# Convolution mixing and routed feed-forward: paired product layout, later sums and turns, x rows loaded a step ahead

**Profile.** The page is one execution under the profiler, slowest core; times in us unless marked ns, Lnnn a source line. Parts: engine busy times, 40 slices in busy tenths (PEclk is TensorE's granted clock), DMA queues, the critical chain, the costliest instruction groups (busy, mean ns, idle before and its releaser), DMA issues.

```text
span 15245.2 us, 197610 instructions
## 1 busy us (share of the span) xinstructions
PE 14289.3 (94%) x67488; PEld 11857.7 (78%) x67489; DVE 5359.1 (35%) x5312; ACT 3085.2 (20%) x4072; POOL 4221.1 (28%) x4357
## 2 busy tenths in 40 slices
PE   7777777769999999999999999999999999999999
PEld 6666666558888888888888888788888888888887
DVE  6656666631221222212212122323112112545544
ACT  3323333211111112211212122312111111111111
POOL 5556666521111111111111111111111111333333
PEclk9888888879999999999999999999999999999999
DMA  3454434331221222212212222423112111665666
GB/s 100 82 82 81 83 82 82 67 74 58 74 76 58 75 75 106 92 58 75 97 68 78 72 90 92 148 74 107 71 59 75 58 60 50 210 208 199 209 208 200
DMA packets 482743, 1491.05 MB, mean 98 GB/s; under 512 B 87745, under 2 KB 87873, under 8 KB 482450
## 3 DMA queue, kind: packets, MB, share of 16 engines
q0 software_dynamic: 286720, 890.00, 17.4%
q1 hardware_dynamic: 177938, 531.68, 13.7%
q10 hardware_dynamic: 17920, 67.12, 1.1%
HBM read 1083.97 MB, written 421.38 MB: 99 GB/s over the span
## 4 chain that ended last, share of the span: by engine, by line
PE 78%; DMA 0%; DVE 0%; issue 0%; ACT 0%; DVEq 0%; ACTq 0%; SPq 0%; POOLq 0%; POOL 0%
PE gps L1255 24%; PE ups L1255 24%; PE yps L1255 24%; PE xps L1262 4%; PE hps L1295 2%; DVE wlo L1183 0%; DMA raw<-in_L_ffn_w_up_dram 0%; ACT whi L1121 0%; DMA xg<-xnd,idx 0%; DVE yrow L1209 0%; DMA picked<-yd,gidx 0%; ACTq L1003 0%; DVEq L1003 0%; DVE xlo L1183 0%; DVE hlo L1183 0%
## 5 line engine op out<-in xcount | busy, mean ns | idle before, releaser
L1100 POOL DMA_INDIRECT yd<-yrow,yidx x544 | 575.8, 1058 | 7815.1 <-DVE yrow L1233 7815.1
L1219 DVE TENSOR_TENSOR hb<-hb,ups 128x512 f32<-128x512 f32 x672 | 461.8, 687 | 6190.9 <-ACT hb L1140 6190.9
L1255 PE MATMUL gps<-whi,xhi 128*128 128x512 f32 x5376 | 2156.0, 401 | 34.5 <-DVE wlo L1183 30.9
L1255 PE MATMUL ups<-whi,xlo 128*128 128x512 f32 x5376 | 2115.6, 394 | 0.0
L1255 PE MATMUL gps<-wlo,xhi 128*128 128x512 f32 x5376 | 2113.9, 393 | 0.0
L1255 PE MATMUL ups<-whi,xhi 128*128 128x512 f32 x5376 | 2110.8, 393 | 0.0
L1255 PE MATMUL gps<-whi,xlo 128*128 128x512 f32 x5376 | 2110.6, 393 | 0.0
L1255 PE MATMUL ups<-wlo,xhi 128*128 128x512 f32 x5376 | 2092.6, 389 | 0.0
L1140 ACT ACTIVATE hb<-gps 128x512 f32<-128x512 f32 x672 | 402.5, 599 | 6727.3 <-PE ups L1255 6717.1
L1255 PE MATMUL yps<-whi,hhi 128*128 128x512 f32 x5376 | 1726.7, 402 | 4.5 <-DVE hlo L1183 4.5
L1255 PE MATMUL yps<-wlo,hhi 128*128 128x512 f32 x5376 | 1674.7, 393 | 0.0
(11 more groups left out here) (165 smaller groups left out, 18316.3 us busy)
## 6 DMA issues: line engine op xcount, KB each, us to landing
raw<-in_L_ffn_w_gate_dram SPq DMA_DIRECT2D x128, 512.0 KB
raw<-in_L_ffn_w_up_dram SPq DMA_DIRECT2D x128, 512.0 KB
raw<-in_L_ffn_w_down_dram SPq DMA_DIRECT2D x64, 1024.0 KB
kT<-in_ctx_dram SPq DMA_DIRECT2D x64, 704.0 KB, 10.7
xin<-in_x_dram SPq DMA_DIRECT2D x64, 512.0 KB
thi<-kph SPq DMA_DIRECT2D x64, 512.0 KB, 6.8
tlo<-kpl SPq DMA_DIRECT2D x64, 512.0 KB, 8.4
xres<-in_x_dram SPq DMA_DIRECT2D x64, 512.0 KB
```

What stands on the lines that cost most here:

```text
L1100: pool.indirect_dma_start(out=yd, in_=yrow[i][:, :], in_offset=None, out_offset=bass.IndirectOffsetOnAxis(ap=yidx[i][:, 0:1], axis=0), bou ...
L1219: dve.tensor_tensor(hb[:, :], hb[:, :], ups[:, :], ALU.mult).then_inc(h_done, 1)
L1255: ins = pe.matmul(ps, rows, w[:, chunk, i * 512:(i + 1) * 512], start=first and n == 0, stop=last_one and n == 2)
```

**Timings so far.**

| what | before |
|---|---|
| median time of 3 executions | 15187.83 us |
| the profiled execution's own time | 15246.89 us |
| its span | 15245.2 us |
| TensorE busy | 14289.3 us (94%) |
| VectorE busy | 5359.1 us (35%) |
| ScalarE busy | 3085.2 us (20%) |
| GpSimd busy | 4221.1 us (28%) |
| mean granted TensorE clock | 0.967 |

**Computes.**

```python
kv  = einsum('bhil,bhjl->bijhl', ctx, ctx)            # 8 channels i, j of a head
y   = causal_convolution(kv, ssm_kernel)[..., :L] + kv * D
x   = x + einsum('bijhl,bhil->bjhl', y, layernorm(x)) # the mixing stage
h   = layernorm(x)                                    # 8192 tokens of 1024
top = 8 of 32 experts for each token, from the 4 best of 8 groups
x   = x + routed_experts(h, top) + shared_expert(h)
```

**Patch.** The product buffer becomes two buffers of one group each. A block's products lie in five planes of 128 columns, two products side by side for each column, so that a sum runs over five pairs; eight of the ten places hold products for every column and the unused ones are zeroed once. Each of the four groups has its own sum, which runs a group after its products: two of the four come in the next step. The output rows are turned after the third convolution group instead of before it, and change places with the rows of the second normalisation; the logits come before the fourth group. x rows get two buffers, and their load is issued first in the step and waits for the transposes of the tile two before. Parts of the routing move to other steps, the routing's wide buffer gets memory of its own, and GpSimd begins the list writes one step later and spreads them over seven steps.

```diff
@@ -35,7 +35,9 @@
 MAIN = LAGS * HD * B
 HALF = HD // 2 * B
 COLS = PAIRS * B
-SLOTS = HD * HD * B
+PLANE = 2 * HD * B
+ROWS = HD // 2 + 1
+SLOTS = ROWS * PLANE
 GROUPS = LB // 2
 NTOK = B * CH
 NTILE = NTOK // P
@@ -221,9 +223,9 @@
         klo = [sb(f"klo{i}", [P, LB, COLS], F32R) for i in range(2)]
         thi = [sb(f"thi{i}", [P, L], F32R) for i in range(2)]
         tlo = [sb(f"tlo{i}", [P, L], F32R) for i in range(2)]
-        prod = sb("prod", [P, LB // 2, HD * HD * B])
+        prod = [sb(f"prod{i}", [P, 2, SLOTS]) for i in range(2)]
         osb = [sb(f"osb{i}", [P, LB, P]) for i in range(2)]
-        xin = sb("xin", [P, L])
+        xin = [sb(f"xin{i}", [P, L]) for i in range(2)]
         xres = sb("xres", [P, L])
         xn2 = [sb(f"xn2{i}", [P, L]) for i in range(2)]
         x2T = sb("x2T", [P, LB, P])
...
@@ -317,6 +319,10 @@
                 return bass.AP(tensor=padded.tensor, offset=n * (L + P), ap=[[1, P], [1, L]])
 
             def step(s):
+                if s.on(NORM):
+                    n, i = s.n(NORM), s.slot(NORM)
+                    wait(sp, xin_mm, n - 1)
+                    sp.dma_start(xin[i][:, :], head_rows(x, n)).then_inc(x_ld[i], 16)
                 if s.on(KVS):
                     n, i = s.n(KVS), s.slot(KVS)
                     if isinstance(n, int) and n == 0:
@@ -332,9 +338,6 @@
                 if s.on(OUT):
                     wait(sp, x2_st, 16 * s.n(OUT))
                     sp.dma_start(xres[:, :], head_rows(x, s.n(OUT))).then_inc(r_ld, 16)
-                if s.on(NORM):
-                    wait(sp, xin_mm, s.n(NORM))
-                    sp.dma_start(xin[:, :], head_rows(x, s.n(NORM))).then_inc(x_ld, 16)
                 if s.on(OUT):
                     sp.wait_ge(normed2, s.n(OUT) + 1)
                     sp.dma_start(x2d[bass.ds(s.n(OUT) * P, P), :], xres[:, :]).then_inc(x2_st, 16)
@@ -382,10 +385,8 @@
                 pair_products(s, 3)
                 kv_lower(s, 2)
                 kv_lower(s, 3)
-                if s.u >= 6 and routes(s, s.u, 1):
-                    list_tokens(s.block - 1, (s.u - 6,))
-                if s.u < 5 and routes(s, s.u, 2):
-                    list_tokens(s.block - 2, ((2,), (3,), (4,), (5,), (6, 7))[s.u])
+                if s.u < 7 and routes(s, s.u, 2):
+                    list_tokens(s.block - 2, ((0,), (1,), (2,), (3,), (4,), (5,), (6, 7))[s.u])
 
             def list_tokens(r, tiles):
                 pool.wait_ge(placed, r + 1)
...
@@ -492,75 +493,70 @@
 
                 if not s.on(k):
                     return
-                n, q, y = s.n(k), qT[s.slot(k)], yps[g % 2]
-                row, at = XC * B, 2 * (g % 2)
+                n, q, y, to = s.n(k), qT[s.slot(k)], yps[g % 2], prod[g % 2]
+                row = XC * B
                 dve.wait_ge(y_mm, GROUPS * n + g + 1)
                 dve.wait_ge(q_copied, n + 1)
-                dve.tensor_tensor(view(prod, at, 0, [[SLOTS, 2], [(HD + 1) * B, LAGS], [1, P]]),
+                dve.tensor_tensor(view(to, 0, 0, [[SLOTS, 2], [2 * (HD + 1) * B, LAGS], [2, P]]),
                                   y[:, :, :].rearrange("p r (d c) -> p r d c", d=LAGS),
                                   view(q, 2 * g, 0, [[row, 2], [0, LAGS], [1, P]]), ALU.mult)
-                dve.tensor_tensor(view(prod, at, 5 * P, [[SLOTS, 2], [P, LAGS - 1], [1, P]]),
+                dve.tensor_tensor(view(to, 0, 1, [[SLOTS, 2], [PLANE, LAGS - 1], [2, P]]),
                                   y[:, :, P:MAIN].rearrange("p r (d c) -> p r d c", d=LAGS - 1),
                                   view(q, 2 * g, B, [[row, 2], [B, LAGS - 1], [1, P]]), ALU.mult)\
                     .then_inc(y_used, 1)
-                dve.wait_ge(y_used, GROUPS * n + g + 1)
-
-            def opposite_pairs(s, k, h):
+
+            def opposite_and_sum(s, k, g):
 
                 if not s.on(k):
                     return
-                n, q = s.n(k), qT[s.slot(k)]
-                y, row, blocks = y4[:, 4 * h:4 * h + 4, :], XC * B, LB // 2
+                n, q, to = s.n(k), qT[s.slot(k)], prod[g % 2]
+                y, row = y4[:, 2 * g:2 * g + 2, :], XC * B
                 dve.wait_ge(y4_mm, n + 1)
-                dve.tensor_tensor(view(prod, 0, (4 * (HD + 1)) * B, [[SLOTS, blocks], [1, HALF]]),
-                                  y, view(q, 4 * h, 0, [[row, blocks], [1, HALF]]), ALU.mult)
-                dve.tensor_tensor(view(prod, 0, HD * B, [[SLOTS, blocks], [(HD + 1) * B, HD // 2], [1, B]]),
+                dve.tensor_tensor(view(to, 0, 2 * 4 * (HD + 1) * B, [[SLOTS, 2], [2, HALF]]),
+                                  y, view(q, 2 * g, 0, [[row, 2], [1, HALF]]), ALU.mult)
+                dve.tensor_tensor(view(to, 0, 2 * HD * B, [[SLOTS, 2], [2 * (HD + 1) * B, HD // 2], [2, B]]),
                                   y.rearrange("p m (c b) -> p m c b", b=B),
-                                  view(q, 4 * h, HALF, [[row, blocks], [B, HD // 2], [1, B]]), ALU.mult)\
+                                  view(q, 2 * g, HALF, [[row, 2], [B, HD // 2], [1, B]]), ALU.mult)\
                     .then_inc(y4_used, 1)
-                dve.wait_ge(y4_used, 2 * n + h + 1)
-
-            def reduce(s, k, h):
-
-                if not s.on(k):
-                    return
-                n = s.n(k)
+                dve.wait_ge(y4_used, GROUPS * n + g + 1)
                 wait(dve, out_mm, n - 1)
-                dve.tensor_reduce(osb[s.slot(k)][:, 4 * h:4 * h + 4, :],
-                                  prod[:, :, :].rearrange("p m (t c) -> p m c t", t=HD), AXX, ALU.add)\
-                    .then_inc(reduced, 1)
-                dve.wait_ge(reduced, 2 * n + h + 1)
+                dve.tensor_reduce(osb[s.slot(k)][:, 2 * g:2 * g + 2, :],
+                                  view(to, 0, 0, [[SLOTS, 2], [2, P], [PLANE, ROWS], [1, 2]]),
+                                  mybir.AxisListType.XY, ALU.add).then_inc(reduced, 1)
+                dve.wait_ge(reduced, GROUPS * n + g + 1)
 
             def step(s):
                 times_queries(s, TAIL, 3)
-                reduce(s, TAIL, 1)
-                if routes(s, 4, 1):
-                    choose(s.block - 1)
-                if routes(s, 5, 1):
+                opposite_and_sum(s, TAIL, 2)
+                times_queries(s, CONV, 0)
+                opposite_and_sum(s, TAIL, 3)
+                if routes(s, 6, 1):
                     count(s.block - 1)
-                times_queries(s, CONV, 0)
                 times_queries(s, CONV, 1)
                 if s.on(NORM):
                     dve.wait_ge(sqrt_in, s.n(NORM) + 1)
                     wait(dve, normed, s.n(NORM))
                     scale_and_shift(sd_in, mv_in).then_inc(scale_in, 1)
-                opposite_pairs(s, CONV, 0)
-                reduce(s, CONV, 0)
+                opposite_and_sum(s, CONV, 0)
+                if routes(s, 4, 1):
+                    choose_groups(s.block - 1)
+                if routes(s, 5, 1):
+                    choose(s.block - 1)
+                if routes(s, 7, 1):
+                    assign(s.block - 1)
+                times_queries(s, CONV, 2)
                 if s.on(OUT):
                     n, xr = s.n(OUT), xres
                     dve.wait_ge(r_ld, 16 * (n + 1))
                     dve.wait_ge(out_mm, n + 1)
                     dve.tensor_tensor(xr[:, :], xr[:, :], ps[:, :], ALU.add).then_inc(out_added, 1)
-                if routes(s, 5, 1):
-                    assign(s.block - 1)
-                times_queries(s, CONV, 2)
+                opposite_and_sum(s, CONV, 1)
                 if s.on(OUT):
                     dve.wait_ge(sqrt_out, n + 1)
                     wait(dve, normed2, n)
                     scale_and_shift(sd_out, mv_out).then_inc(scale_out, 1)
-                opposite_pairs(s, CONV, 1)
-
-            def choose(r):
+
+            def choose_groups(r):
 
                 dve.wait_ge(scored, r + 1)
                 link(dve.tensor_tensor(sb_[:, :, :], sc[:, :, :],
...
@@ -654,6 +652,9 @@
             dve.sem_inc(rank_used, 1)
             dve.memset(kp[:, 0:P - 1], 0.0).then_inc(kp_zero, 1)
             dve.memset(zero_i, 0).then_inc(kp_zero, 1)
+            for to in prod:
+                v = view(to, 0, 3 * PLANE + 1, [[SLOTS, 2], [2, 2 * P]])
+                dve.memset(v, 0.0)
             dve.memset(kp[:, P - 1 + L:P + L], 0.0)
             dve.memset(cnt[:, :], 0.0)
             dve.wait_ge(setup_ld, 80)
...
@@ -716,36 +712,41 @@
                 conv(s, 0)
                 if s.on(INS):
                     pe.wait_ge(normed, s.n(INS) + 1)
-                    free(s)
+                    wait(pe, q_copied, s.past(INS))
+                    wait(pe, x2T_copied, s.past(ROUTE))
+                    wait(pe, out_added, s.past(OUT))
                     for m in range(LB):
-                        last = pe.transpose(ps[:, m * P:(m + 1) * P], xin[:, m * P:(m + 1) * P], ident)
```

(58 more changed lines are left out.)

**After the run.** The edit saved 3.1% of the run time.

The changed kernel takes 14712.43 us (median of 4; 14705.8 to 14717.69) against 15184.42 us (median of 4) before: ratio 0.9689, 95% interval 0.9672 to 0.9706, 472 us less. The forecast time was 14,700 us. The profiled execution before ran some 60 us above the timed median, so the two spans differ by 533 us. The first gather of the feed-forward stage starts at 3197.58 us before and at 2664.96 us after, also 533 us: the whole difference lies ahead of that stage.

What follows compares the result with a forecast made beforehand. No engine is full; waits between engines set the routed step, about 47 us. Expected 38 us: 9 us x 52 steps = 470 us, about 2 us per early step, some 490 us: 15,188 to 14,700 us, range 14,540 to 14,930.

Steps and rivals of the forecast that it cites:

- ScalarE waits 10.8 us a step for the x rows: Mixing stage: ScalarE waits 400.7 us in 37 steps for x rows, loaded only after TensorE read the single buffer.
- The load has a whole step: Mixing stage, x rows: with two x buffers the load has a whole step, and ScalarE's wait should go.
- Turning the output rows late: Mixing stage: turning output rows after the third group gives sums and addition some 10 us more convolution to hide under.
- No change was counted for VectorE's sums: VectorE's sums: 18.6 us instead of 14.9 at the old price; adjacent pairs should be cheaper, so no change counted.
- The routing was not in the sum: Mixing stage: routing on VectorE still holds up a product in some steps; no size given.
- The size: Mixing stage: 9 us x 52 routed steps and about 2 us in each early unrouted one, some 490 us.
- The early term: Early unrouted steps of the mixing stage: about 2 us saved in each.
- The routed term: Routed steps of the mixing stage: from about 47 to 38 us, 9 us x 52 steps = 470 us.
- The rival: Mixing stage: interleaved writes double the products' cost, sums keep their price; 50 us steps, 15,350 us; chance of slower 0.03.
- 8 list writes in every routed step: GpSimd in routed steps: 8 list writes at 0.96 us, 0.38 us between; with all products about 33 us.

**Why the time was right, and which reasons were not.**

The main cause of the 472 us is the earlier load of the x rows (two buffers, the load first in the step). Alone in the kernel before it gave a ratio of 0.9849 (229 us), and without it the rest of the change gave only 0.9914 (131 us). The second is the paired layout of the products: with it added to the x load, and two small changes of VectorE's order, 0.9849 became 0.9734, 175 us more. Undone alone in the changed kernel the layout costs 61 us, since the rest of the change covers part of what it gives. The routing spread over more steps brought the 0.9734 to 0.9668, which is the whole change's 0.9689 (0.9672 to 0.9706) within the intervals. The late turns of the output rows and the four split sums, one by one or together, could be put back without loss (0.9695, 0.9693, 0.9668).

Routed steps are those in which GpSimd writes token lists, about 52 of the 64; waits are summed from 500 to 2300 us of a profile, all of it routed but for the first step or two, unless said otherwise.

- **ScalarE waits 10.8 us a step for the x rows, and that wait should go; behind it stand the statistics, the scale, the sums and the residual addition, for which TensorE waits.** The path was right: with the x load alone ScalarE's wait for x fell from 400.7 to 120.5 us, and TensorE's wait for the residual addition from 8.5 us each (323.9 us in 38 waits) to 4.5 (178.1 in 40).
- **The load has a whole step.** It does not run a step ahead: SyncE issues it behind the stores of the step before, which wait for the second normalisation. In an unrouted step it is issued 3.8 us before the load of the kernel rows instead of 4.7 us behind it, 8.5 us earlier. The single buffer was only part of the delay: SyncE waited 74.2 us in 26 waits for TensorE to have read it, 2.9 us each. How much is due to the second buffer and how much to the place among the loads, no run separates. In the changed kernel ScalarE's wait is 3.2 us a step (146.3 us over 45 steps), not nothing. Its microseconds were not the price either: with the x load and the late turns ScalarE waited 423.7 us for x, with the x load alone 120.5 us, and the first of the two is the faster kernel (0.9768 against 0.9849).
- **Turning the output rows late gives the sums and the addition some 10 us more of convolution to hide under.** This was the step that failed. The third group is 33 matmuls 0.23 us apart, 7.6 us and not 10. TensorE's wait for the addition, 8.5 us a step before, is gone after the change, but with the turns alone put back the kernel took 0.9695 of the time before, the same. The late turn is one way to end that wait, and not always worth something: with the x load and the unpaired sums in two halves it gave 123 us (0.9849 to 0.9768), and with the shorter paired sums it gave nothing. With the turns and the two halves both put back in the changed kernel TensorE waited 177.1 us for the addition, and the time was no longer (0.9668).
- **No change was counted for VectorE's sums.** The term was mis-sized. By 2,820 ns for 2,560 elements a paired sum costs 1.10 ns an element, an unpaired one 3,876 / 2,048 = 1.89 ns; a step's sums fell from 14.9 to 11.3 us. The saving is not paid by VectorE's own share, since it is not full; in an unrouted step it is paid because the residual addition stands behind two sums in VectorE's order. With the x load alone the addition started 22.57 us after the first of the two sums and TensorE waited 4.75 us; with the paired layout added it started after 17.61 us and TensorE did not wait. In the routed steps the traces show it only in part: TensorE's waits for the addition, but for five long ones behind the choice of experts, fell from 178 to 88 us. The Trainium skill, on its page "SBUF — State Buffer" (section "Door 1: The DMA port swizzle"), says that SBUF has cachelines of 16 bytes and that at least two accesses to a line are needed for full bandwidth. The two prices per element agree: two fp32 neighbours to a line cost 1.10 ns, and one every 512 bytes 1.89 ns.
- **The routing was not in the sum.** In its old steps it costs 58 us (0.9727), or 100 us where the turns and the two halves are old too (0.9734 against 0.9668).
- **The size.** I expected 9 us for each of 52 routed steps and 2 us in the early ones. Counted by matmuls in the profiled executions both lost 7.9 us: 41.8 to 33.9 us and 47.9 to 40.0 us. The early term was too small by 6 us a step, since there the wait for the addition, 56.8 us in 8 waits from 120 to 450 us, went altogether, and with it the slow clock behind each wait: the granted clock there rose from 0.91 to 0.99. The routed term was too large by 1 us or, since the timed gain is 472 us and not the 533 of the profiles, by some 2 us by estimate. The two errors work against each other, and the good time owes something to that.
- **The rival fell.** The forecast gave a slower kernel if interleaved writes double the cost of the products. They do not: 1,225 against 1,223 ns.

Open is how much of the 6 us between a routed step of 40 us and an unrouted one of 34 each cause takes. One is in the trace of the changed kernel: after the last lists of every eight tiles GpSimd waits for the landing of its list writes before it builds the next pair products. ScalarE's copy of the turned x rows stands behind those products, and TensorE needs it before the turn of the second normalisation's rows (timeline: start, duration, wait):
```profile
1134.62 0.96 POOL L176 DMA_INDIRECT lists<-toki,place  x1 [0.30 <-issue]
...
1149.13 2.22 POOL L363 TENSOR_TENSOR kv<-kT 128x1024 f32<-128x1024 f32 x1 [13.55 <-DMA lists<-toki,place]
...
1151.80 1.16 ACT L414 ACTIVATE khi<-kv 128x1152 fp32r<-128x1152 f32 x1 [37.13 <-POOL kv L366]
...
1153.78 0.48 ACT L422 ACTIVATE qT<-ps 128x384 f32<-128x384 f32 x1
...
1154.36 1.94 PE L729 MATMUL ps<-con_sb,xn 128*128 128x128 f32 x8 [26.75 <-issue]
```
The profile names no releaser for TensorE, but in all five long waits there, 18.4 to 26.8 us and 117 us in sum, it starts 0.1 us after that copy ends; over 45 steps they are 2.6 us a step. The forecast counted 8 list writes in every routed step; the last of the eight has 16, and the wait for their landing was put at nothing. No run took that wait away, so what it is worth is not shown.

**What to carry to other kernels.**

A wait that several engines take part in can be ended in several ways, and undoing one part of a change shows only what the other parts do not cover; build up from the kernel before as well as down from the kernel after. Where TensorE waits for a short operation, look at what stands ahead of that operation in its engine's order: here, added to the x load, 4 us off two sums gave 175 us (with two small changes of order) and a reordering of three engines 123 us. A wait names a cause, not a price: ScalarE waited 423.7 us for x in one kernel and 120.5 us in a slower one, and 177.1 us of TensorE's own wait for the addition came back without a loss of time.

**What the runs showed of the hardware.**

Of a strided sum on VectorE it matters whether the elements have a neighbour: reading pairs of fp32 cost 1.10 ns an element, as much as the contiguous sum of the routing (1.12 ns), although the pairs lie 1,024 bytes apart; single elements 512 bytes apart cost 1.89 ns. The contiguous sum, kernel after, 1000 to 2000 us:
```profile
L643 DVE TENSOR_REDUCE wpick<-wide 128x2048 f32 x3 | 6.9, 2286 | 0.5 <-DVE wide L641 0.5
```

After a wait TensorE can run at half its clock. In the kernel before, ahead of a wait of 5.11 us matmuls start 0.23 us apart; behind it they start 0.43 us apart at a granted clock of 0.50, the lower level of 1.2 GHz (297 to 301 us), then 0.23 us apart at 1.00, the level of 2.4 GHz (302 to 310 us). Timeline, two stretches of one step:
```profile
296.90 1.94 PE L736 MATMUL ps<-con_sb,xn 128*128 128x128 f32 x8 [5.11 <-DVE xres L553]
...
299.49 0.63 PE L696 MATMUL yps<-khi,tlo 128*128 128x512 f32 x1
299.92 0.63 PE L696 MATMUL yps<-khi,thi 128*128 128x512 f32 x1
...
302.50 0.39 PE L696 MATMUL yps<-khi,tlo 128*128 128x512 f32 x1
302.72 0.39 PE L696 MATMUL yps<-khi,thi 128*128 128x512 f32 x1
```
So a wait costs more than its length, and the mean clock of the routed steps is still 0.92 after the change.

A product of one column on VectorE with both inputs in SBUF took 0.16 us or up to 2.72 us. In the mixing stage of the kernel after, 47 of 128 took over 0.3 us, and each of these ended within 0.15 us of a GpSimd operation on two tensors; none of the short ones ran inside one. An example from the timeline:
```profile
1366.60 2.69 DVE L489 TENSOR_TENSOR sd_out<-mv_out,sd_out 128x1 f32<-128x1 f32 x1
...
1367.00 2.25 POOL L363 TENSOR_TENSOR kv<-kT 128x1024 f32<-128x1024 f32 x1
```
Both end at 1369.3 us. The large products, which read one input from PSUM, stayed at 1.2 us.

The load of the ctx rows (704 KB) landed 8.7 us after its issue from 120 to 450 us, where no list is written, and 17.1 us after it from 500 to 2300 us, where GpSimd writes lists (medians, kernel after). No run separates the list writes from what else differs there.
